# Two-layer graph block on one core: graph stage and power iteration in one slot loop, states turned by identity products in PSUM

## The edit

Stage 1 becomes one loop of slots that begins with the first chunk. In a slot TensorE does both graph products, both weight products, one trace product and one squaring, each for a unit one or two apart, so all 16 squarings are done there. The normalised input is made by GpSimd, which also raises each chunk's variance to the power -0.5; ScalarE takes the first product out of PSUM and makes the squarings' results; the moments of later chunks are taken half a chunk a slot. The maximal row sum goes through TensorE and VectorE instead of a GpSimd all-reduce. Buffers `u` and `y1` are single instead of double. Stage 3 does no squarings: TensorE multiplies each state half by an identity and sums both in PSUM; for odd units a product of the identity with `X` starts the same sum and ScalarE copies the result out, and for even units VectorE adds `X` as before. The final product with `S` comes ahead of the turns; the mask and the bf16 identity are made here. Loops of the hardware become unrolled code. The diff, cut to its core:

```diff
-                            sp.dma_start(bg0[:], d["bg0"].to_broadcast([P, D])).then_inc(consts_loaded, 16)
-                            sp.dma_start(cols[:], d["cols"]).then_inc(consts_loaded, 16)
+
+                    sp.dma_start(adjT[:], d["adjT"]).then_inc(adjT_loaded, 16)
+                    x_chunk(0)
+                    sp.dma_start(adj_sb[:], d["adj"]).then_inc(adj_loaded, 16)
+                    sp.dma_start(Wg[:], d["Wg"]).then_inc(gcn_loaded, 16)
+                    sp.dma_start(bg0[:], d["bg0"].to_broadcast([P, D])).then_inc(gcn_loaded, 16)
...
-
-                    for n in range(W_PARTS):
+                    ln0_rstd.start(pool)
+
+                    def make_u(unit):
+                        pool.wait_ge(ln0_rstd.sem, ln0_rstd.done(unit // 2))
+                        pool.wait_ge(u_lo.sem, u_lo.done(unit - 1))
+                        for k in range(UT):
+                            tile = unit * UT + k
+                            last = nc.gpsimd.tensor_scalar(u32[:, k, :], X[:, tile, :], rstd[:, tile:tile + 1],
+                                                           nmr[:, tile:tile + 1], ALU.mult, ALU.add)
+                        last.then_inc(u_made.sem, 1)
+                        pool.wait_ge(u_made.sem, u_made.done(unit, 1))
+                        nc.gpsimd.tensor_scalar(u32[:], u32[:], 0.0, None, ALU.max).then_inc(u_made.sem, 1)
+
+                    def split_u(unit):
+                        pool.wait_ge(u_hi.sem, u_hi.done(unit))
+                        pool.wait_ge(a0_mm.sem, a0_mm.done(unit - 1))
+                        nc.gpsimd.tensor_tensor(u[1][:], u32[:], u[0][:].bitcast(F32), ALU.subtract).then_inc(u_lo.sem, 1)
+
+                    def split_w(n):
                         pool.wait_ge(w_hi, n + 1)
                         hi, lo = (w_part(k, n) for k in range(2))
                         nc.gpsimd.tensor_tensor(lo, w_raw_part(n), hi.bitcast(F32), ALU.subtract).then_inc(split, 1)
-                    nc.gpsimd.tensor_tensor(bias[:], bias_raw[:, 0, :], bias_raw[:, 1, :], ALU.add).then_inc(split, 1)
+
+                    rstd_of_chunk(pool, 0)
+                    make_u(0)
+                    split_u(0)
+                    make_u(1)
+                    for t in range(UNITS):
+                        if t + 1 < UNITS:
+                            split_u(t + 1)
+                        if t % 2 == 0 and t // 2 + 1 < CHUNKS:
+                            rstd_of_chunk(pool, t // 2 + 1)
+                        if t + 2 < UNITS:
+                            make_u(t + 2)
+                        if 0 <= t - W_FIRST < W_PARTS:
+                            split_w(t - W_FIRST)
+                        if t == W_FIRST + W_PARTS:
+                            pool.wait_ge(weights_loaded, 64)
+                            nc.gpsimd.tensor_tensor(bias[:], bias_raw[:, 0, :], bias_raw[:, 1, :],
...
+                    def moments_x(c, halves=(0, 1)):
+                        dve.wait_ge(x_loaded[c], 16)
+                        for half in halves:
+                            for k in range(c * CHUNK + half * UT, c * CHUNK + (half + 1) * UT):
+                                last = nc.vector.bn_stats(bn[:, k, :], X[:, k, :])
+                        if halves[-1] == 1:
+                            last.then_inc(ln0_stats.sem, 1)
+                            dve.wait_ge(ln0_stats.sem, ln0_stats.done(c, 1))
+                            moments_of(dve, bn[:, c * CHUNK:(c + 1) * CHUNK, :], mo0[:, c, :, :], ln0_stats, c, 1)
...
+                    moments_x(0)
+                    dve.wait_ge(adj_loaded, 16)
                     nc.vector.tensor_tensor(S[:], adj_sb[:], adjT[:], ALU.add).then_inc(eig, 1)
-                    nc.vector.tensor_scalar(maskb[:], adj_sb[:], 0.0, MASKED, ALU.is_le, ALU.mult)
                     nc.vector.tensor_reduce(rowsum[:], adj_sb[:], AX.X, ALU.add).then_inc(stats, 1)
...
+                    last.then_inc(bias0_made, 1)
...
                     nc.vector.scalar_tensor_tensor(M[:], ident2[:], shift[:], S[:], ALU.mult, ALU.add).then_inc(eig, 1)
-                    dve.wait_ge(eig, 8)
+                    moments_x(1)
+                    nc.vector.tensor_copy(Wg1[0][:], Wg[:, 1, :]).then_inc(g_split, 1)
...
+                                            ALU.subtract).then_inc(g_split, 1)
+                    dve.wait_ge(row_mm, 1)
                     for k in range(2):
-                        last = nc.vector.tensor_copy(rowsum_b[:, k, :], ps[:, 0, 0:T])
...
+                    def split_a1(unit):
                         dve.wait_ge(a1_hi.sem, a1_hi.done(unit))
                         nc.vector.tensor_tensor(A1[1][:], ps[:, PS_A1, :], A1[0][:].bitcast(F32),
                                                 ALU.subtract).then_inc(a1_lo.sem, 1)
...
+                    def trace_of(n):
+                        dve.wait_ge(tr_mm.sem, tr_mm.done(n))
+                        dve.wait_ge(m_made.sem, m_made.done(n - 1))
+                        nc.vector.reciprocal(trace_r[:], ps[:, PS_TR, 0:1]).then_inc(tr_used.sem, 1)
+
+                    for t in range(UNITS + 2):
+                        if t >= 2:
+                            take_y1(t - 2)
+                        if t < UNITS:
+                            trace_of(t)
+                            make_y0(t)
+                        if 1 <= t <= UNITS:
+                            split_a1(t - 1)
+                        if t < UNITS:
+                            make_h1(t)
+                        if t >= 2:
+                            make_lo(t - 2)
+                        if t // 2 + 2 < CHUNKS:
+                            moments_x(t // 2 + 2, (t % 2,))
...
+                    def split_u(unit):
                         act.wait_ge(u_made.sem, u_made.done(unit))
-                        act.wait_ge(a0_mm.sem, a0_mm.done(unit - 2))
-                        nc.scalar.activation(u[0][:, par, :, :], u32[:], ACT.Copy).then_inc(u_hi.sem, 1)
-
-                    def make_hi(unit, par):
+                        act.wait_ge(a0_mm.sem, a0_mm.done(unit - 1))
+                        nc.scalar.activation(u[0][:], u32[:], ACT.Copy).then_inc(u_hi.sem, 1)
+
+                    def take_a0(unit):
+                        act.wait_ge(a0_mm.sem, a0_mm.done(unit))
+                        act.wait_ge(w0_mm.sem, w0_mm.done(unit - 1))
+                        nc.scalar.activation(A0[:], ps[:, PS_A0, :], ACT.Copy).then_inc(a0_out.sem, 1)
+
+                    def make_hi(unit):
                         act.wait_ge(y1_out.sem, y1_out.done(unit))
-                        nc.scalar.activation(nodes_of(Hhi, unit), y1[:, par, :, :],
-                                             ACT.Relu).then_inc(hi_made.sem, 1)
+                        nc.scalar.activation(nodes_of(Hhi, unit), y1[:], ACT.Relu).then_inc(hi_made.sem, 1)
+
+                    def split_a1(unit):
+                        act.wait_ge(a1_mm.sem, a1_mm.done(unit))
+                        act.wait_ge(w1_mm.sem, w1_mm.done(unit - 1))
+                        nc.scalar.activation(A1[0][:], ps[:, PS_A1, :], ACT.Copy).then_inc(a1_hi.sem, 1)
 
...
+                    def sum_squares(n):
+                        act.wait_ge(tr_mm.sem, tr_mm.done(n - 1))
+                        nc.scalar.activation(sq_junk[:], M[:], ACT.Square, accum_out=squares[:]).then_inc(sum_sq.sem, 1)
+
+                    def make_m(n):
+                        act.wait_ge(tr_used.sem, tr_used.done(n))
+                        act.wait_ge(sq_mm.sem, sq_mm.done(n))
+                        nc.scalar.activation(M[:].rearrange("p a b -> p (a b)"), ps[:, PS_SQ, :], ACT.Copy,
+                                             scale=trace_r[:]).then_inc(m_made.sem, 1)
+                        act.wait_ge(m_made.sem, m_made.done(n))
+
+                    def split_w(n):
+                        if n == 0:
+                            act.wait_ge(weights_loaded, 64)
+                        nc.scalar.activation(w_part(0, n), w_raw_part(n), ACT.Copy).then_inc(w_hi, 1)
+
+                    act.wait_ge(eig, 7)
+                    sum_squares(0)
+                    split_u(0)
+                    take_a0(0)
+                    for t in range(UNITS + 2):
+                        if t + 1 < UNITS:
+                            split_u(t + 1)
+                        if t >= 2:
+                            make_hi(t - 2)
+                        if 1 <= t <= UNITS:
+                            split_a1(t - 1)
+                        if t < UNITS:
+                            make_h1(t)
+                            make_m(t)
+                            sum_squares(t + 1)
+                        if t + 1 < UNITS:
+                            take_a0(t + 1)
+                        if 0 <= t - W_FIRST < W_PARTS:
+                            split_w(t - W_FIRST)
 
...
+                    def graph_h(unit):
+                        pe.wait_ge(h1_lo.sem, h1_lo.done(unit))
```

(217 more changed lines are left out.)

193 lines of the change are left out of this document (69 added, 124 removed).

## What the kernel has to compute

```python
h = relu(layernorm(x))
h = relu(einsum('ts,bsh->bth', adj, h @ Wg0 + bg0))
h = relu(einsum('ts,bsh->bth', adj, h @ Wg1 + bg1))
for p in 1..4:                       # LSTM over windows of p nodes
    last = lstm_last(windows(h, p));  h = h.at[:, idx_p, :].set(last)
x = x + h
h = relu(layernorm(x))
lam_max = eigvalsh(adj)[-1] + 1e-08
L_norm = 2 * adj / lam_max - I
# graph convolution with L_norm, masked attention, MLP, three layer norms
x = x + second_layer(h, L_norm, adj)
```

## The kernel as it stood

| | us |
|---|---|
| median of 3 runs | 944.55 |
| lowest, highest | 943.41, 945.23 |
| the profiled execution, its own time | 941.61 |
| its span in the trace | 939.4 |
| TensorE busy | 818.4 (87%) |
| VectorE busy | 678.3 (72%) |
| ScalarE busy | 616.6 (66%) |
| GpSimd busy | 337.1 (36%) |
| first graph product starts | 54.48 |
| last state half of the graph stage written | 144.6 |
| last state of the LSTM written | 409.84 |
| Laplacian of the second layer ready | 454.94 |

### Its profile

One profiled execution on the slowest core, in us unless ns is written; L12 is line 12 of the kernel. 1 busy time (PEld: TensorE's weight loads), 2 busy tenths in 40 slices (PEclk: granted clock), 3 DMA queues, 4 the chain that ended last, 5 costly groups with the idle time before them and its releaser, 6 DMA issues.

```text
span 939.4 us, 19936 instructions
## 1 busy us (share of the span) xinstructions
PE 818.4 (87%) x7056; PEld 652.5 (69%) x7056; DVE 678.3 (72%) x1492; ACT 616.6 (66%) x1206; POOL 337.1 (36%) x358
## 2 busy tenths in 40 slices
PE   2669987899999999967279999999999999997993
PEld 2558876677788877755257777777777777775662
DVE  4639995987777777657446777777777777774996
ACT  1568867975756665523357777777777777775674
POOL 0322210000000000048133555555555555553876
PEclk9979998999999999979689999999999999998997
DMA  8000000000000000000000000000000000000012
GB/s 330 20 0 1 0 0 1 1 0 1 1 1 1 0 1 1 1 0 0 1 1 2 2 2 1 0 0 0 0 0 0 0 0 0 1 2 1 35 67 79
DMA packets 5805, 13.00 MB, mean 14 GB/s; under 512 B 896, under 2 KB 2048, under 8 KB 5504
## 3 DMA queue, kind: packets, MB, share of 16 engines
q1 hardware_dynamic: 5760, 12.41, 3.5%
HBM read 8.21 MB, written 4.19 MB: 13 GB/s over the span
## 4 chain that ended last, share of the span: by engine, by line
PE 13%; issue 10%; DVE 10%; POOL 10%; ACT 7%; DVEq 0%; POOLq 0%; ACTq 0%
PE ps L1433 3%; PE ps L1418 2%; ACT z L1090 2%; ACT prob L1109 2%; ACT probT L1116 2%; POOL rs L967 2%; POOL z L976 1%; PE ps L1408 1%; PE ps L1340 1%; POOL X L1003 1%; POOL x L978 1%; POOL V L990 1%; PE ps L1353 1%; DVE bn L1317 1%; POOL V L992 1%
## 5 line engine op out<-in xcount | busy, mean ns | idle before, releaser
L620 PE MATMUL ps<-Hhi,WX 128*128 128x512 f32 (+2 forms) x460 | 152.9, 398 | 9.2 <-ACT go_l L662 4.7
L733 POOL TENSOR_TENSOR h_sum<-Hhi,Hlo 128x512 f32 x16 | 31.1, 1954 | 284.2 <-PEq L76 280.4
L1109 ACT ACTIVATE prob<-ps,negmax 128x256 f32<-128x256 f32 x256 | 100.1, 479 | 24.4 <-DVE negmax L1234 24.4
L1240 DVE TENSOR_TENSOR probT<-ps,probT 128x1024 f16<-128x1024 f32 x64 | 78.3, 1223 | 48.8 <-ACT probT L1116 48.5
L620 PEld LDWEIGHTS ps<-Hhi,WX 128*128 128x128 f32 x460 | 87.5, 190 | 34.1 <-ACT go_l L662 10.9
L620 PE MATMUL ps<-Hlo,WX 128*128 128x512 f32 (+2 forms) x230 | 90.7, 394 | 0.0
L1433 PE MATMUL ps<-V,probT 128*128 128x33 bf16 x2560 | 74.9, 177 | 16.6 <-DVE probT L1240 13.3
L1234 DVE TENSOR_REDUCE negmax<-ps 128x4 f32<-128x1024 f32 x64 | 78.0, 1220 | 14.3 <-PE ps L1408 13.6
L1433 PEld LDWEIGHTS ps<-V,probT 128*128 128x128 f16 x2560 | 70.1, 96 | 25.7 <-DVE probT L1240 13.5
L662 ACT ACTIVATE gi_l<-ps,bias 128x512 f32<-128x512 f32 (+2 forms) x66 | 44.5, 675 | 57.2 <-PE ps L620 55.5
L620 PE MATMUL ps<-hhi_l,WH 128*128 128x512 f32 (+2 forms) x256 | 73.6, 389 | 3.0 <-DVE hhi_l L709 3.0
(11 more groups left out here) (191 smaller groups left out, 2149.7 us busy)
## 6 DMA issues: line engine op xcount, KB each, us to landing
X<-in_x SPq DMA_DIRECT2D x8, 512.0 KB, 8.9
out<-res SPq DMA_DIRECT2D x16, 256.0 KB, 2.0
W_raw<-in_Wih SPq DMA_DIRECT2D x1, 1024.0 KB, 12.4
W_raw<-in_Whh SPq DMA_DIRECT2D x1, 1024.0 KB, 13.3
rows<-in_rows SPq DMA_DIRECT2D x1, 576.0 KB, 14.9
adj_sb<-in_adj SPq DMA_DIRECT2D x1, 256.0 KB, 2.7
adjT<-in_adjT SPq DMA_DIRECT2D x1, 256.0 KB, 2.9
W<-in_W SPq DMA_DIRECT2D x2, 128.0 KB, 9.1
```

The costliest lines, as they stand in the source:

```text
L620: return nc.tensor.matmul(ps[:, 4 * L + g, 0:N], W[:, w, p - 1, g * P:(g + 1) * P], v, start=start, stop=stop)
L1109: last = nc.scalar.activation(prob[:, s % 2, h, :], scores(s)[:, h, :], ACT.Exp, bias=negmax[:, s % 2, h:h + 1])
L1240: nc.vector.tensor_tensor(lo, ps[:, PS_T:PS_T + 2, :].rearrange("p a b -> p (a b)"), hi, ALU.subtract).then_inc(pT_lo.sem, 1)
```

## Measured

Slower: a run takes 0.52% more time than it did.

The change made the kernel slower by half a per cent: 949.56 us median of 14 runs (946.03 to 951.93) against 944.8 us (941.22 to 945.52) for the kernel before, a ratio of 1.0052 with a 95% interval of 1.0038 to 1.0067.

| part | before, us | after, us | difference |
|---|---|---|---|
| up to the graph stage's last state half | 144.60 | 143.58 | -1.0 |
| LSTM | 265.24 | 265.16 | -0.1 |
| stage 3, from the LSTM's last write to the Laplacian | 45.10 | 51.51 | +6.4 |
| second layer | 484.46 | 488.15 | +3.7 |

The account below looks back on a forecast made before the run. TensorE was taken to bound the graph stage, which would end 2 to 3 us later; stage 3 would take 9 us less. The sum, -6 to -7 us, gave 939 us, 80% range 925 to 956.

Parts of the forecast that it names:

- The stage, forecast at 36 us: Stage 3, from the LSTM's last write to the Laplacian: about 36 us against 45, 9 us less.
- the price of the turns: Stage 3, TensorE: about 1 us per even unit, 2 us per odd one with X, 24 us for all.
- The other two terms of the stage: Stage 3: 3.6 us for the early product with S at the low clock, and 7 us of tail.
- its strongest way to slower: Graph stage: GpSimd becomes the slot's bound; an 8 us slot gives about 955 us; slower of any kind 0.29.
- 147 forecast: End of the graph stage: near 147 us, 2 to 3 us later than before the change.
- The first slot: Graph stage: starts at about 22 us, behind a chain of some 13 us after the first load.
- fifteen slots of 7.0 us: Graph stage: squaring and trace product bring each slot to about 7.0 us; sixteen slots are 112 us.
- the 7 us allowed for the lower clock and for waits: Graph stage: 4 us at the lower clock plus 3 us for waits between the engines' fixed orders.

## Looking back

### Why the prediction was wrong

**The main cause.** In the stage after the LSTM, where TensorE turns the states by identity products, the change reads the weights of 128 float32r products from the state buffers at every 16th column, 64 bytes apart. Such a product takes 0.22 us at 1.2 GHz and at 2.4 GHz, and while the stream of them ran, the clock stayed at 1.2 GHz for 37 of 41 us, so the products with `X` between them took double time too. The stage, forecast at 36 us, took 51.5 us where the kernel before took 45.1. With the same count and shape of products on neighbouring columns the stage took 33.3 us and the kernel 933.8 us, and with every second column the kernel took 933.2 us, each against 943.2 or 943.3 us for the kernel before measured beside it; with the stride it took 949.6 against 944.8 us.

**Where the sum went wrong.** The failed step is the price of the turns: 24 us, as 1 us for an even unit with its eight identity products and 2 us for an odd one with `X` besides. They took 41 us, from 412.4 to 453.5 us. The count was right, the price was not: 128 products at 0.217 us are 27.8 us and eight products with `X` at 1.7 us are 13.5 us. One us for eight is 0.12 us a product. The only row that the forecast named for it was four transposes in 0.60 us, and those read a summed tile whose columns are neighbours; how the new weights lie in memory was not looked at. On neighbouring columns a pair of units took 2.65 us at 2.4 GHz, which is 21 us for all eight pairs, so the price holds for such weights. The other two terms of the stage held: 3.75 us for the product with `S` at the low clock (forecast 3.6), and 6.8 us of tail (forecast 7). The three terms add up to 34.6 us; nothing in the forecast accounts for the rest of its 36.

The Trainium skill, in "Advanced Engine Details and Errata", section "SBUF Cachelines", says that cachelines are 16 bytes and that at least two hits on one are needed "to absorb SRAM access latency". By that rule columns 8 bytes apart are free and columns 64 bytes apart are not. At 2.4 GHz the runs agree with both: 0.12 us a product with every second column, against 0.11 us for neighbours, and 0.22 us with every 16th. At 1.2 GHz they show hardly any penalty: 0.22 against 0.21 us.

**The clock was a second error.** The forecast charged the low clock to the product with `S` alone. In the changed kernel it stayed low until about 449 us, through work without a gap in the profile. On neighbouring columns it rose about 6 us after TensorE's first work of the stage, with every second column after 12 us, and it stayed up. With eight microseconds of dense products put ahead of the turns, these began at 2.4 GHz, but the clock fell twice within them. What each part cost can be read from a pair of units with its one product with `X`: with the stride 5.21 us at 1.2 GHz and 4.26 us at 2.4 GHz, on neighbouring columns 2.65 us at 2.4 GHz. Over eight pairs that would be 7.6 us for the low clock and 12.9 us for the stride at the high clock. At 1.2 GHz alone the stride is nearly free (5.12 us a pair with every second column), so the loss comes from both together: the pace that does not rise with the clock, and the clock that does not rise. That the clock followed the stride rests on one profile of each kernel; the times of all runs bear it out, as the fourteen with the stride took 946.0 to 951.9 us and the eight without it 929.7 to 936.1. Why it stays low under such products is not settled by these runs. Taking the products with `X` and ScalarE's copies out brought the kernel to 938.3 us, so beside the strided products they were a large part of the cost.

**GpSimd as the bound of the slots: named, and real.** The forecast named this as its strongest way to slower, with 8 us for a slot of the graph stage and 955 us for the kernel. The mechanism came true in half of the slots: GpSimd was busy 61.1 of 64 us, and the eight slots that also split LSTM weights, from 46.5 to 109.5 us, took 7.9 us each. The other seven starts that can be measured lie about 7.2 us apart. A normalised unit costs GpSimd 4.0 us, and its power for eight columns 2.1 us. Leaving one maximum of 1.49 us a unit out ended the stage 12.7 us earlier and brought the kernel to 936.9 us, against 943.3 for the kernel before measured beside it. The stage still ended at 143.6 us, against 147 forecast and 144.6 before, and that is in part luck. The first slot began at 18.6 us and not 22. From the first slot to the last took 113.3 us, where fifteen slots of 7.0 us would be 105; the 7 us allowed for the lower clock and for waits covered most of the rest. The last slot and the last unit took 11.6 us instead of 14. The 955 us came from charging 8 us to all sixteen slots.

**What was right.** Moving the squarings into the graph stage, with what else changed there, gains. With the changed graph stage kept and the states again summed on GpSimd and transposed, the stage that turns them took 39.6 us instead of 45.1, and the kernel 938.0 us against 943.3 for the kernel before: 5.3 us gained. The whole change lost 4.8 us against the kernel before measured with it. So turning the states by strided identity products, with the products with `X` and the copies that belong to them, costs about 10 us (11.6 by the two medians, 949.6 and 938.0, which were not taken together), which is more than the whole of the loss. The forecast expected them to add to the gain, and on neighbouring columns they did.

**A smaller part.** In the profiled pair the second layer took 3.7 us longer, which the forecast put at nothing. Both kernels run the same 5184 matmuls there, and TensorE was busy 437.3 us instead of 433.7 over them, at a mean clock of 0.95 instead of 0.96. The first unit ran at a clock of 0.50 until 485 us and reached its first mask product 26.4 us after the Laplacian instead of 24.9 us; on neighbouring columns and with every second column, where the clock was up in the stage before, it was 25.4 and 25.3 us. The layer is the same in the variants of the changed kernel and took 485.5 to 490.8 us in their profiles, its length rising with TensorE's busy time. So this part is in the main time at the low clock, and it differs between executions and variants by more than the 3.7 us. The profiled execution of the kernel before was also 3 us faster than its median, and how much of the 3.7 us belongs to the change stays open.

### What to carry to other kernels

Before a product replaces a copy or a transpose, look at the address step of its weights and not only at its shape: here, at 2.4 GHz, 64 bytes between columns doubled the time of a 128-column product, and 8 bytes cost almost nothing. Take the price of an instruction from a row with the same access pattern, and treat new work for which no row exists as an open term of the sum. A stage whose TensorE is busy all the time may still run at the low clock; work out the sum at that level too.

### What was not expected of the hardware

- A float32r product of 128 columns whose weights lie 64 bytes apart starts every 0.22 us at both clock levels; with weights 4 or 8 bytes apart it is 0.21 us at 1.2 GHz, and 0.11 and 0.12 us at 2.4 GHz. At the low level the stride costs next to nothing.
- With no gap in the profile TensorE stayed at 1.2 GHz for 37 us under such products (412.4 to 449.1 us), and in another run fell from 2.4 to 1.2 GHz twice under them.
- GpSimd's maximum with a constant on 128x512 floats took 1.49 us, more than its subtraction of two such tensors at 1.27 us. Its power took 1.02 us for four columns and 1.65 to 2.2 us for eight. Four scale-and-shift instructions of 128x128 took, from 38 us on, 1.74 us and 3.1 to 3.3 us in turn; which neighbour stretched every second set was not tried.
